# Projections of all token tiles moved into the first tile's scans, with the residual kept in two alternating buffers

## The diff under test

All 48 projections of all four tiles are computed while the first tile is scanned: each weight block is used for every tile (five products, or four for c) and then dropped; ScalarE adds the bias and gathers tiles 1 to 3 in a staging buffer, which SyncE writes as f32 to `proj`. Later tiles read dt, b and c from there by DMA, and `wpb` is gone. The bf16 tokens of all four tiles are in SBUF from the start. 72 instead of 112 FFN blocks are converted during the first tile's scans; the other 120 are converted during its FFN, half on ScalarE and half on VectorE, in eight slots, and TensorE reads them straight from the slot in that tile (they are written to `wfb` as well). `x1f` is gone: tile t's residual, its normalised form and the FFN's sum all live in `rt[t % 2]`. The states' last column is copied by ScalarE, two at a time, not by VectorE. END goes from 44 to 45 windows, and the second layer norm of the tile before starts a window earlier.

```diff
-END = 44
-NSTG = 4
+END = 45
+LEAD = 3
+NDIR = 8
-CONV0 = 112
+CONV0 = 72
...
-    order = [("p", 0, 0, 0), ("p", 0, 0, 1)]
+def proj_units():
+    pre = [(0, 0, -1), (0, 0, 0), (0, 1, -1), (0, 1, 0)]
+    at = []
     for ec in range(EC):
+        us = [(0, j, p) for j in range(2) for p in range(1, NT)] if ec == 0 else []
+        if ec + 1 < EC:
+            us += [(ec + 1, j, p) for j in range(2) for p in range(-1, NT)]
+        us += [(ec, 2, p) for p in range(NT)]
...
-    wpb = nc.dram_tensor("wpb", [NP0 * 128, 2048], BF16, kind="Internal").ap()
     wfb = nc.dram_tensor("wfb", [NCONV * 128, 2048], BF16, kind="Internal").ap()
-    x1f = nc.dram_tensor("x1f", [D, TOK], F32, kind="Internal").ap()
+    proj = nc.dram_tensor("proj", [NP0 * 128, (NT - 1) * S], F32, kind="Internal").ap()
...
+                def proj_out(i):
+                    ec, j = proj_blk(i)
+                    row = (ec * 3 + j) * 128
+                    sy.wait_ge(s_pe, n_proj(i))
+                    sy.dma_start(out=proj[row:row + 128, :], in_=pst[i % 2]).then_inc(s_pp[i % 2], 16)
...
                 def wmix_in(i):
...
+                    if i >= 3:
+                        gp.wait_ge(s_un, n_proj(i - 3))
+                    gp.dma_start(out=ring[:, i % 3 * 2048:(i % 3 + 1) * 2048],
+                                 in_=wmix[row:row + 128, :]).then_inc(s_wp[i % 3], 16)
...
+                def unit(n):
+
+                    ec, j, part = UN[n]
+                    i = PROJ_NO[(ec, j)]
+                    te.wait_ge(s_wp[i % 3], 16 * (i // 3 + 1))
+                    if n >= 8:
+                        te.wait_ge(s_pe, n - 7)
+                    t = max(part, 0)
+                    a, b = (0, WARM) if part < 0 else (WARM, S0) if part == 0 else (0, S)
                     for k in range(EC):
+                        mm = te.matmul(ps[n % 8][:, 0:b - a], ring4[:, i % 3, k, :],
+                                       u_bf[t][:, k, a:b], start=(k == 0), stop=(k == EC - 1))
+                    mm.then_inc(s_un, 1)
...
+                def weights(t, b):
+
+                    c = CONV_OF[b]
+                    if t == 0 and c >= CONV0:
+                        if conv_on_vector(c):
+                            te.wait_ge(s_csv, conv_done(c))
+                        else:
+                            te.wait_ge(s_csa, conv_done(c))
+                        return cvs[conv_slot(c)].rearrange("p (k e) -> p k e", k=16)
+                    q = ring_no(t, b)
+                    te.wait_ge(s_wl[q % RING], 16 * (q // RING + 1))
+                    return ring4[:, q % RING]
...
                 for t in range(NT):
                     for w in range(NW):
-                        if t + 1 < NT:
-                            for ec, j in proj_in_window(w):
-                                proj(t + 1, ec, j)
...
+                def take(n):
...
+                    if part >= 1:
+                        i = PROJ_NO[(ec, j)]
+                        if part == 1 and i >= 2:
+                            se.wait_ge(s_pp[i % 2], 16 * (i // 2))
+                        se.activation(out=pst[i % 2][:, (part - 1) * S:part * S], in_=src,
+                                      func=AF.Identity, bias=bias).then_inc(s_pe, 1)
...
+                def carry_out(t, s):
+
+                    xps, st = pick(t)[1], pick(t)[6]
+                    se.wait_ge(s_scan, t * EC * N + s + 2)
+                    se.activation(
+                        out=carry[:, s:s + 2].rearrange("p (s o) -> p s o", o=1),
+                        in_=xps[:, s % 4:s % 4 + 2, st - 1:st], func=AF.Copy).then_inc(s_cp, 1)
...
                     for _ in UN_STEP[s]:
+                        na += take(un)
+                        un += 1
...
-                    if n % 4 == 3:
-                        ve.wait_ge(s_scan, gn + 1)
-                        ve.tensor_copy(
-                            carry[:, k - 3:k + 1].rearrange("p (s o) -> p s o", o=1),
-                            xps[:, :, st - 1:st]).then_inc(s_cp, 1)
```

More of the change, by code:

```diff
@@ L76, in blk_dn, with f_order @@
     return [2 * c * 48 + 32 + hc, (2 * c + 1) * 48 + 32 + hc]
-def block_order():
-    order = [("p", 0, 0, 0), ("p", 0, 0, 1)]
+def f_order(t):
+    order = []
+    for w in range(NW):
+        kind, c, a, n = ffn_window(t, w)
+        for i in range(a, a + n):
+            if kind == "gu":
+                order += [blk_gu(t, c, i, 0), blk_gu(t, c, i, 1)]
+            else:
+                order += blk_dn(t, c, i)
+    return order
+F0 = f_order(0)
+COPIED = [p for p in range(NCONV) if (p + 1) * CONV0 // NCONV > p * CONV0 // NCONV]
@@ new lines, with n_blk, ring_no, conv_slot @@
+DIRECT = [p for p in range(NCONV) if (p + 1) * CONV0 // NCONV == p * CONV0 // NCONV]
+CONV = [F0[p] for p in COPIED + DIRECT]
+CONV_OF = {b: c for c, b in enumerate(CONV)}
+F_AT = {(t, b): t * NCONV + p for t in range(NT) for p, b in enumerate(f_order(t))}
+RING_AT = COPIED + list(range(NCONV, NT * NCONV))
+def n_blk(t, b):
+    return F_AT[(t, b)] + 1
+def ring_no(t, b):
+    return CONV_OF[b] if t == 0 else CONV0 + F_AT[(t, b)] - NCONV
+def conv_slot(c):
+    return c % 4 if c < CONV0 else (c - CONV0) % NDIR
@@ new lines, in conv_use, with conv_on_vector, conv_done, conv_step @@
+def conv_use(c):
+    if c < CONV0:
+        return c // 4 + 1
+    d = c - CONV0
+    return d // NDIR + 1 + (CONV0 // 4 if d % NDIR < 4 else 0)
+def conv_on_vector(c):
+    return c >= CONV0 and (c - CONV0) % 2 == 1
+def conv_done(c):
+    if c < CONV0:
+        return c + 1
+    return (c - CONV0) // 2 + 1 + (0 if conv_on_vector(c) else CONV0)
+def conv_step(c):
+    return 4 + c * 252 // CONV0
+def conv_at(s):
+    return [c for c in range(CONV0) if conv_step(c) == s]
+def direct_in_window(w):
+    return [CONV0 + d for d, p in enumerate(DIRECT) if p // 4 == w]
@@ L98, in block_order @@
[L98 to L113, removed]
+            us += [(ec + 1, j, p) for j in range(2) for p in range(-1, NT)]
+        us += [(ec, 2, p) for p in range(NT)]
+        steps = {n: [] for n in range(N)}
+        first = 8 if ec + 1 == EC else 1
+        two = max(len(us) - 14, 0)
+        k = 0
+        for n in range(first, N):
+            for _ in range(2 if n - first < two else 1):
+                if k < len(us):
+                    steps[n].append(us[k])
+                    k += 1
@@ new lines, in proj_units, with step_taken, proj_blk @@
+        at += [steps[n] for n in range(N)]
+    return pre, at
+UN_PRE, UN_STEP = proj_units()
+UN = UN_PRE + [u for us in UN_STEP for u in us]
+UN_AT = {u: n for n, u in enumerate(UN)}
+NUN = len(UN)
+def step_taken(n):
+    n -= len(UN_PRE)
+    for s, us in enumerate(UN_STEP):
+        if n < len(us):
+            return max(s, 0)
+        n -= len(us)
+def proj_blk(i):
+    if i < 2:
+        return 0, i
+    if i >= NP0 - 1:
+        return EC - 1, 2
+    ec, r = divmod(i - 2, 3)
+    return (ec, 2) if r == 2 else (ec + 1, r)
@@ L116, in gu_unit, with n_proj @@
+PROJ_NO = {proj_blk(i): i for i in range(NP0)}
+def n_proj(i):
+    ec, j = proj_blk(i)
+    return UN_AT[(ec, j, NT - 1)] + 1
 def gu_unit(t, c, j):
@@ L128, in dn_off, with ln_sequence, n_stat @@
     return 2 * ((64 // halves(t) - 3) % 3)
[L131 to L143, removed]
-    for t in range(NT):
[L145 to L153, removed]
+def ln_sequence():
+    seq = [("ln1", 0, 0), ("ln1", 0, 1)]
+    for t in range(NT):
+        if t >= 1:
+            seq += [("ln2", t - 1, 0), ("ln2", t - 1, 1)]
+        if t + 1 < NT:
+            seq += [("ln1", t + 1, 0), ("ln1", t + 1, 1)]
     seq += [("ln2", NT - 1, 0), ("ln2", NT - 1, 1)]
     return {key: i for i, key in enumerate(seq)}
-P_SEQ = p_sequence()
-def n_pseq(*key):
-    return 80 + P_SEQ[key] + 1
+LN_SEQ = ln_sequence()
+def n_stat(*key):
+    return NUN + LN_SEQ[key] + 1
 def build_nc():
@@ L237, in build_nc @@
         ub = sb("ub", EC * S, BF16)
[L238 to L242, removed]
+        rt = [sb(f"rt{i}", EC * S) for i in range(2)]
+        rt3 = [r[:].rearrange("p (k t) -> p k t", k=EC) for r in rt]
         ab_m, xp_m = sb("ab_m", 4 * S), sb("xp_m", 4 * S)
@@ L259, in build_nc, with r_blk @@
         uc0 = [ab_m[:, i * S0:(i + 1) * S0] for i in range(2)]
+        rt_bf = rt[0][:].bitcast(BF16).rearrange("p (h k t) -> p h k t", h=2, k=EC)
+        u_bf = [ub0, ub[:].rearrange("p (k t) -> p k t", k=EC), rt_bf[:, 0], rt_bf[:, 1]]
+        r_home = [w_m[:, 0:S], dt_m[:, S:2 * S], sg[:, 0:S], sg[:, S:2 * S],
+                  x1n[:, 6 * S:7 * S], x1n[:, 7 * S:8 * S], w_m[:, S:2 * S], uc_m[:, S:2 * S],
+                  ab_m[:, 3 * S:4 * S], xp_m[:, 3 * S:4 * S], acc2_s[:], acc2_q[:], tmp[:],
+                  rt[1][:, 15 * S:16 * S], rt3[0][:, 14, :], rt3[0][:, 15, :]]
+        pst = [ring[:, 3 * 2048 + i * 3072:3 * 2048 + (i + 1) * 3072].bitcast(F32)
+               for i in range(2)]
+        cvs = ([h_bf[:, (16 + 4 * i) * 512:(20 + 4 * i) * 512] for i in range(4)]
```

(213 more changed lines are left out.)

452 lines of the change are left out of this document (182 added, 270 removed).

## The computation

```python
# width 2048, state 16, feed-forward 8192 with integer weights
dt = softplus(u @ Wdt + bdt) + 1e-4
b, c = u @ Wb + bb, u @ Wc + bc
x_s = exp(dt_s * A) * x_{s-1} + dt_s * b_s * B_base * u_s      # 16 states for each channel
y_s = sum_n(c_s * C_base * x_s) + D * u_s
x1 = layernorm(u + y)
h = silu(x1 @ Wg.T) * (x1 @ Wu.T)       # W = (q - 128) * scale, q int32 in DRAM
out = layernorm(x1 + h @ Wd.T)
```

## Where the time went without the edit

| | value |
|---|---|
| time, median of 3 (lowest, highest) | 4206.74 us (4201.44, 4452.61) |
| the profiled execution: time, span of its slowest core | 4228.17 us, 4226.3 us |
| TensorE busy | 3577.7 us, 85% |
| VectorE busy | 2859.1 us, 68% |
| ScalarE busy | 1953.6 us, 46% |
| first layer-norm sum on TensorE (end of the first tile's scans) | at 859.9 us |
| DRAM read, written | 784.84 MB, 159.38 MB |
| chain that ended last | TensorE 70%, DMA 19%, issue 5%, VectorE 4% |

### Its profile

One profiled execution on the slowest core, in us unless ns is written; L12 is line 12 of the kernel. 1 busy time (PEld: TensorE's weight loads), 2 busy tenths in 40 slices (PEclk: granted clock), 3 DMA queues, 4 the chain that ended last, 5 costly groups with the idle time before them and its releaser, 6 DMA issues.

```text
span 4226.3 us, 51404 instructions; the slowest of 8 cores (4156.0 to 4226.3 us)
## 1 busy us (share of the span) xinstructions
PE 3577.7 (85%) x15904; PEld 1605.3 (38%) x15904; DVE 2859.1 (68%) x3558; ACT 1953.6 (46%) x2329; POOL 277.8 (7%) x516
## 2 busy tenths in 40 slices
PE   4343444169999999999999999999999999999996
PEld 2121221024444444344444444444444434444442
DVE  4788888866877778779778777797787862110013
ACT  3666666656575757355435543554355431000000
POOL 1011111010000000001000000010000000000000
PEclk9677676579999999999999999999999999999887
DMA  9999999979999998557444456564444456544332
GB/s 190 209 220 223 221 220 219 225 207 269 270 274 262 266 273 233 181 164 220 156 159 158 159 157 200 154 227 158 158 157 159 156 168 193 187 151 143 125 125 94
DMA packets 231231, 812.35 MB, mean 192 GB/s; under 512 B 27824, under 2 KB 36400, under 8 KB 230960
## 3 DMA queue, kind: packets, MB, share of 16 engines
q1 hardware_dynamic: 139824, 503.88, 36.2%
q0 software_dynamic: 63488, 204.51, 26.5%
q10 hardware_dynamic: 27648, 100.68, 6.0%
HBM read 784.84 MB, written 159.38 MB: 223 GB/s over the span
## 4 chain that ended last, share of the span: by engine, by line
PE 70%; DMA 19%; issue 5%; DVE 4%; ACT 2%; another core or an unknown queue 0%; POOL 0%; ACTq 0%; DVEq 0%; POOLq 0%; SPq 0%
PE ps L486 41%; PE ps L505 17%; PE ps L458 11%; DMA hp<-wff 10%; DMA wfb<-hp 5%; DMA ring<-wfb 2%; DMA ring<-wpb 1%; DVE rt L952 1%; DMA r<-u 1%; ACT x1n L624 1%; DVE ya L856 0%; ACT ab_m L624 0%; PE ps L468 0%; PE ps L445 0%; DVE r L995 0%
## 5 line engine op out<-in xcount | busy, mean ns | idle before, releaser
L486 PE MATMUL ps<-x1n,ring 128*128 128x512 bf16 x8192 | 1836.7, 386 | 49.9 <-ACT x1n L672 35.2
L486 PEld LDWEIGHTS ps<-x1n,ring 128*128 128x128 bf16 x8192 | 810.9, 99 | 1065.3 <-issue 195.3
L905 DVE TENSOR_TENSOR_SCAN xp_m<-ab_m,carry,w_m 128x512 f32<-128x512 f32 x768 | 982.1, 1279 | 154.5 <-ACT ab_m L624 128.1
L505 PE MATMUL ps<-hp,ring 128*128 128x512 bf16 x4096 | 915.4, 387 | 4.7 <-DMA ring<-wfb 4.7
L624 ACT ACTIVATE ab_m<-dt_m,Ak_t,A_t 128x512 f32<-128x512 f32 x768 | 583.0, 805 | 296.3 <-DVE xp_m L905 229.0
L984 DVE SCALAR_TENSOR_TENSOR hp<-ps,us_t,sg 128x512 bf16<-128x512 f32 x256 | 189.1, 749 | 694.1 <-ACT sg L742 584.5
L505 PEld LDWEIGHTS ps<-hp,ring 128*128 128x128 bf16 x4096 | 406.3, 99 | 509.8 <-issue 90.2
L458 PE MATMUL ps<-ub,ring 128*128 128x512 bf16 x2304 | 522.1, 384 | 90.6 <-ACT c_b L609 69.6
L905 DVE TENSOR_TENSOR_SCAN hp<-x1n,r 128x768 f32<-128x768 f32 x256 | 448.7, 1753 | 127.7 <-ACT x1n L624 118.9
L856 DVE SCALAR_TENSOR_TENSOR ya<-xp_m,cbb_t,ya 128x512 f32<-128x512 f32 x720 | 523.7, 727 | 0.3
L643 ACT ACTIVATE hp<-hp 128x2048 bf16<-128x2048 bf16 x192 | 364.0, 1909 | 316.7 <-DMA hp<-wff 316.4
(11 more groups left out here) (75 smaller groups left out, 1406.4 us busy)
## 6 DMA issues: line engine op xcount, KB each, us to landing
ring<-wfb SPq DMA_DIRECT2D x768, 512.0 KB, 3.5
hp<-wff POOLq DMA_DIRECT2D x192, 512.0 KB, 10.8
wfb<-hp ACTq DMA_DIRECT2D x192, 512.0 KB, 9.1
ring<-wpb SPq DMA_DIRECT2D x144, 512.0 KB, 3.6
ring<-wmix POOLq DMA_DIRECT2D x48, 512.0 KB, 12.6
wpb<-ring SPq DMA_DIRECT2D x48, 512.0 KB, 8.2
x1f<-rt POOLq DMA_DIRECT2D x64, 256.0 KB, 4.1
r<-x1f POOLq DMA_DIRECT2D x64, 256.0 KB, 7.3
```

The costliest lines, as they stand in the source:

```text
L486: mm = te.matmul(ps[2 * (j % 3) + up][:], ring4[:, i % RING, k, :], x1n3[:, k, :], start=(k == 0), stop=(k == EC - 1))
L505: mm = te.matmul(ps[(hc + dn_off(t)) % 6][:], ring4[:, i % RING, k, :], h3[:, kk, :], start=(kk == 0), stop=(kk == nj - 1))
L905: ve.tensor_tensor_scan(out=xps[:, n % 4, :], data0=abs_[:, n % 4, :], data1=ws[ec % 2], initial=0.0 if t == 0 else carry[:, k:k + 1], op0 ...
```

## Expected

From about 860 us on TensorE was taken to set the time; after the change, 850 (first stage) + 780 (DMA-bound) + 2 x 725 (VectorE and TensorE) + 715 + 40 = 3835 us, less 20: 3820 us, between 3720 and 3950 us.

## Timing with the edit

Run time went up by 2.0%.

| | before | after |
|---|---|---|
| median | 4207.3 us | 4413.92 us (4 runs) |
| executions that the ratio compares | 4201 to 4208 us | 4278.85 and 4301.61 us |
| profiled execution: time, slowest span | 4228.17, 4226.3 us | 4301.61, 4300.1 us |
| DRAM read, written | 784.84, 159.38 MB | 667.40, 155.19 MB |

The ratio of after to before is 1.0202, with a 95% interval of 1.0135 to 1.0269: slower, though the interval leaves open whether by more than 2%.

The account below looks back on a forecast made before the run.

Parts of the forecast that it names:

- the sum (3835 us): Whole kernel: 850 + 780 + 2 x 725 + 715 + 40 us, less 20 us for the profiled span's excess over the median.
- One term of the sum: First tile's FFN, beside second tile's scans: bound by DMA near 780 us instead of 900.
- 120 conversions instead of 80 meet fewer ring loads: First tile's FFN: 120 x 4.8 + 72 x 1.6 + 53 for inputs, about 750 us of DMA time.
- queue shares: First tile's FFN: a conversion costs about 3.5 us of all DMA engines, a write 1.3, a ring load 1.6.
- 900 us before: First tile's FFN: the length the prediction gave this stage before the change, against 780 us after.
- The later tiles' 522 us of projections: Moved into first stage: TensorE's total there about 750 us, scans about as much; stage keeps its length, about 850 us.
- the feared low clock: First stage: TensorE stays at the lower clock as waits break its work; 750 us become up to 1500.
- The middle tiles: Each loses 174 us on TensorE; VectorE's 665 us and TensorE's 680 wait for each other: 725 us each instead of 853.
- the end 755 us: Last tile's FFN stays at 715 us, with 40 us of layer norms.
- The DMA engines' 780 us: First tile's FFN: DMA work of about 750 us binds the stage near 780 us.
- The slow outcome that the prediction named: First stage at TensorE's lower clock, total about 4500 us; chance of slower by over 2% was 0.02.

## Looking back

### Why the prediction was wrong

The kernel was forecast at 3820 us, with a chance of 0.95 that it would be faster by over 2%, and took 4279 to 4302 us. One term of the sum failed, and it is 458 of the 465 us between the sum (3835 us) and the profiled span (4300.1 us): the first tile's FFN, with the second tile's scans beside it, was put at 780 us, as bound by the DMA engines, and took 1238 us, with the DMA engines only 0.61 busy from 1000 to 1900 us.

**Main cause.** In that stage TensorE reads 120 blocks straight from slots in which VectorE or ScalarE has just subtracted 128, and VectorE's subtractions for window w+1 stand behind all scan steps of window w. VectorE cannot finish reading window w's sums out of PSUM before TensorE has computed them, then scans for about 12 us, and only then does the 0.69 us that TensorE is waiting for. From 1000 to 1900 us TensorE waited 267 us for VectorE's subtractions and 86 us for ScalarE's. With nothing changed but the place of the subtractions, ahead of the scans on VectorE and, on ScalarE, of the decays (the exponentials that the scans use), the stage fell from 1238 to 816 us and the kernel took 3857.14 us beside 4197.0 us of the kernel before. With VectorE's alone moved, the stage was 944 to 968 us on six cores and 1020 and 1028 us on two that had a lower clock, and the kernel 4064.7 us by the slowest; with ScalarE's alone, 1265 us and 4308.49 us, no gain. With both left behind the scans but done two windows ahead, the stage was 860 us, the kernel 3902.41 us, ratio 0.9297 (0.9275 to 0.932).

**The step that failed.** The prediction costed this stage by occupancy alone: "120 conversions instead of 80 meet fewer ring loads", priced by queue shares, took the largest sum and called it the bound. It did not ask in which order VectorE gets to a conversion. In the kernel before, a block was converted, stored and loaded again, and its conversion stood right behind ScalarE's silus, ahead of the decays; the change made TensorE's next weights depend on an instruction at the tail of VectorE's window. The Trainium skill says in "PSUM — Partial Sum Buffer", section "Engine vs sequencer instructions", that the queues of ScalarE, VectorE and GpSimd are strict FIFO. The trace agrees: the conversion at 1442.68 us came after the last scan step of its window and ran without a wait for its block's load, while TensorE had been idle for it for over 13 us. The prediction also set its 780 us against 900 us before; the stage had taken 854 us.

**What was missed besides.** With the waits the clock fell, for which the prediction had no term in this stage: from 900 to 1600 us it was 0.81 where the kernel before had 1.00. By an estimate from busy time per matmul (251 ns, and 228 ns once both engines' subtractions stand first, at a clock of 0.95), 71 of the 422 us between those two stages are slower matmuls; the rest is idle time.

**What was right.** The later tiles' 522 us of projections fitted into the first stage, which took 860 us as before (850 forecast): TensorE went from under half busy to 707 of 760 us at a clock of 0.94, so that the feared low clock there did not come. The middle tiles took 726 and 720 us (725 forecast) instead of 855 and 850, with VectorE and TensorE both over nine tenths busy from 2750 to 3550 us, and the end 755 us, as forecast. The DMA engines' 780 us did not bind as the kernel was written, but with the subtractions first on both engines they are 0.90 busy from 900 to 1600 us, and the stage takes 816 us: as a floor the estimate was near. That kernel, at 3857 us, lies within the range that was given (3720 to 3950 us).

**The other side.** The slow outcome that the prediction named was TensorE at its lower clock in the first stage, its work broken by waits, for about 4500 us in all. Broken work did come, but in the next stage and from another cause, and the idle time itself cost far more there than the clock.

### What to carry to other kernels

When a product is made to read a buffer straight after another engine's small step, find that step's place in its engine's program and add up what stands ahead of it, in the same window and behind what wait. If that engine's window begins with a wait for the consumer's current window, all its work of the window becomes serial with the consumer, however idle both are: put the step ahead of the bulk work (816 us for the stage here), or do it for the window after next (860 us), which asks for the data sooner. In a page the sign is a stage where every engine and the DMA are half busy and the wait is for an instruction of well under a microsecond.

### What the runs showed of the hardware

The less TensorE waited, the higher was its clock. From 900 to 1600 us it was busy 424 of 700 us in the changed kernel, 530 with VectorE's conversions ahead of the scans (on core 0), 578 with both two windows ahead and 597 with both ahead of the scans; the granted clock was 0.81, 0.90, 0.92 and 0.95. In the changed kernel the first 16 matmuls after a wait of 5 to 14 us took 5.3 to 6.5 us, against 3.62 us for the 16 that followed: TensorE went on below the upper of its two levels (2.4 GHz) and was back at it by the next block.

The clock also differed between cores of one execution, and not by their waits. With VectorE's conversions alone ahead, core 4 was granted 0.80 from 900 to 1600 us and core 0 0.90, while TensorE waited 127 us for ScalarE's conversions on core 4 and 137 us on core 0; 16 matmuls without a wait took 4.38 and 3.62 us. Whoever takes a stage's length from the slowest core alone reads such a difference as the edit's.

The same conversion of 128x2048 bf16 values in place took 685 ns on VectorE and about 1900 ns on ScalarE. The Trainium skill gives 693 ns for a bf16 `tensor_scalar` of 2048 columns in "VectorE: DVE Perf Modes", section "The perf-mode tier table (the rule you actually need)"; the trace agrees. It was the engine with the quick conversion that held the kernel up.
